# A graph network's last stage on VectorE alone, with beta added in the first layer

**Profile.** The page is one execution under the profiler, slowest core; times in us unless marked ns, Lnnn a source line. Parts: engine busy times, 40 slices in busy tenths (PEclk is TensorE's granted clock), DMA queues, the critical chain, the costliest instruction groups (busy, mean ns, idle before and its releaser), DMA issues. The chain is left out here.

```text
span 3543.8 us, 71899 instructions
## 1 busy us (share of the span) xinstructions
PE 2723.6 (77%) x10748; PEld 1345.2 (38%) x10749; DVE 2476.8 (70%) x4728; ACT 1855.2 (52%) x7107; POOL 2334.5 (66%) x2872
## 2 busy tenths in 40 slices
PE   5757777777877778788888888888888888888650
PEld 3634444444444444333333333333333333333220
DVE  5664444454444444488888888888888888888989
ACT  2601212111211111388888888888888888888130
POOL 0147776677767677377777777777777777777435
PEclk9968898889888988999999999999999999999985
DMA  4413333334433334588888888888888888888528
GB/s 124 132 46 112 116 111 111 111 111 117 117 106 114 112 103 123 169 271 274 275 279 268 276 266 280 275 278 275 276 276 274 277 271 276 273 275 273 184 79 213
DMA packets 268026, 699.86 MB, mean 197 GB/s; under 512 B 41836, under 2 KB 88636, under 8 KB 267792
## 3 DMA queue, kind: packets, MB, share of 16 engines
q0 software_dynamic: 163328, 547.48, 49.0%
q1 hardware_dynamic: 104464, 150.31, 13.9%
HBM read 617.39 MB, written 80.24 MB: 197 GB/s over the span
## 5 line engine op out<-in xcount | busy, mean ns | idle before, releaser
L904 ACT ACTIVATE arena<-arena 128x64 f32<-128x64 f32 x5104 | 1269.1, 334 | 15.1
L736 POOL DMA_INDIRECT arena<-xg_rows,gather_rows x928 | 889.9, 959 | 528.7 <-issue 233.4
L748 POOL DMA_INDIRECT arena<-kv_rows,gather_rows x928 | 906.6, 977 | 499.7 <-issue 440.1
L1443 PE MATMUL bank<-arena 128*128 x1856 | 922.5, 620 | 310.6 <-DVE arena L1229 226.8
L1229 DVE TENSOR_TENSOR arena<-arena,bank 128x1024 f32<-128x1024 f32 x464 | 566.1, 1220 | 271.8 <-PE bank L1443 147.4
L1443 PEld LDWEIGHTS bank<-arena 128*128 128x128 f32 x1856 | 315.5, 189 | 743.3 <-issue 743.3
L1397 PE MATMUL bank<-arena 128*128 128x512 f32 x1176 | 549.3, 626 | 21.7 <-DVE arena L1175 14.5
L1242 DVE TENSOR_REDUCE arena<-arena 128x16 f32<-128x1024 f32 x464 | 561.5, 1210 | 0.0
L1182 DVE SCALAR_TENSOR_TENSOR arena<-arena,att,bank 128x128 f32<-128x128 f32 x464 | 159.4, 344 | 563.2 <-PE bank L1409 399.2
L1462 PE MATMUL bank<-arena 128*64 128x260 f32 x3712 | 517.8, 398 | 9.4 <-DVE att L1220 8.6
L1409 PE MATMUL bank<-arena 128*128 128x128 f32 x1856 | 344.4, 329 | 209.2 <-DVE arena L1182 150.5
(11 more groups left out here) (161 smaller groups left out, 1847.9 us busy)
## 6 DMA issues: line engine op xcount, KB each, us to landing
kv_rows<-arena SPq DMA_DIRECT2D x49, 512.0 KB
arena<-in_x_dram SPq DMA_DIRECT2D x96, 256.0 KB, 2.9
arena<-xg_rows,gather_rows POOLq DMA_INDIRECT x928
arena<-kv_rows,gather_rows POOLq DMA_INDIRECT x928
x_rows<-arena SPq DMA_DIRECT2D x98, 128.0 KB
h_rows<-arena SPq DMA_DIRECT2D x98, 128.0 KB
q_rows<-arena SPq DMA_DIRECT2D x49, 256.0 KB
arena<-q_rows SPq DMA_DIRECT2D x98, 128.0 KB
```

What stands on the lines that cost most here:

```text
L736: pool.indirect_dma_start(out=xg_in[:, 2 * it.r + t, :], out_offset=None, in_=xg_dram, in_offset=bass.IndirectOffsetOnAxis(ap=gather_rows[ ...
L748: pool.indirect_dma_start(out=kv_in[:, it.r % RING, t, :], out_offset=None, in_=kv_dram, in_offset=bass.IndirectOffsetOnAxis(ap=gather_row ...
L904: last = nc.scalar.activation(message[:, it.r % RING, t, h, 0:DH], kv_in[:, it.r % RING, t, D + h * DH:D + (h + 1) * DH], ACT.Copy, scale= ...
L1443: last = nc.tensor.matmul(bank[:, 2 * (it.r % 2) + t, :], onehotT[:, it.r % 2, t, :], q_ring[:, bass.ds(windows[t] % QR * D, D)], start=Tr ...
```

**Timings so far.**

| | before |
|---|---|
| median of 3 runs | 3554.66 us (3554.0 to 3554.68) |
| profiled execution, its own time | 3545.5 us |
| its span | 3543.8 us |
| busy: TensorE, VectorE, ScalarE, GpSimd | 2723.6, 2476.8, 1855.2, 2334.5 us |
| 1500 to 3250 us (attention edges): DMA share, GB/s | 0.84, 275 |
| 3450 to 3500 us (`finish`): VectorE, GpSimd busy | 49.27, 32.09 us of 50 |
| 3450 to 3500 us: DMA share, GB/s | 0.83, 221 |
| `attend`'s multiplication (line 1270), mean of one | 679 ns |
| matmul of the sums for the mean (line 1477), mean of one | 636 ns, 96 of them |

**Reference program.**

```python
h = jnp.maximum(_layernorm(x, axis=-1), 0.0)
x = x + _L0_gnn_ref(h, edge_index, edge_weight, W_gcn, b_gcn, W_fc, b_fc)
h = jnp.maximum(_layernorm(x, axis=-1), 0.0)
x = x + _L1_gnn_ref(h, edge_index, virt_h, virt_edge_index, Wq, Wk, Wv, bn_gamma, bn_beta)

# the end of _L1_gnn_ref:
h = x + h_attn                                   # x here: the layer's input
mean = jnp.mean(h, axis=0)
var = jnp.mean(jnp.square(h - mean), axis=0)
return (h - mean) * jax.lax.rsqrt(var + 1e-05) * bn_gamma + bn_beta
```

**Modification.** GpSimd does nothing in the last stage any more. In `attend`, VectorE does all 49 additions of h1, not every second one, and it issues the next block's multiplication ahead of a block's addition. In `finish` it likewise issues the next block's scaling first. Beta is added in the first layer: VectorE writes x1 + beta over the block's x, and that is stored in x1's place. So the next block's x is loaded only when these stores have landed. The ring of x1 rows read back has 16 blocks instead of 8, with loads 13 blocks ahead instead of 5. Beta lies, once loaded, where the rows of W_fc were. Besides, the five semaphores that engines count up behind some waits become one, `go`.

```diff
+XROWS = 16
+XAHEAD = 13
+        beta_b = w_fc_rows.rearrange("p k n -> p (k n)")
-        x1_in = c.take(ROWS, D)
+        x1_in = c.take(XROWS, D)
-        beta_b = c.take(HD)
...
         # sync engine, first layer
+            sp.wait_ge(fcT_in_psum, 1)
+            sp.dma_start(beta_b, beta.rearrange("(a n) -> a n", a=1).broadcast_to([P, D])).then_inc(beta_in, 16)
             def step1(turn, place):
-                it = Item(turn, place, 1, NB)
-                if it.exists:
-                    it.wait(sp, x1_ready, back=1)
-                    sp.dma_start(used(x, it.n, x_in), node_rows(x, it.n)).then_inc(x_back, 16)
                 it = Item(turn, place, 0, NB)
                 if it.exists:
+                    it.wait(sp, x1_with_beta)
                     it.wait(sp, h1_ready)
                     for w in range(2):
                         nodes = slice(w * WINDOW, (w + 1) * WINDOW)
-                        for to, frm in ((x1_dram, x1), (h1_dram, h1)):
+                        for to, frm in ((x1_dram, x_in), (h1_dram, h1)):
                             sp.dma_start(...).then_inc(rows_stored, 16)
+                it = Item(turn, place, 1, NB)
+                if it.exists:
+                    it.wait(sp, rows_stored, back=1, per=64)
+                    sp.dma_start(used(x, it.n, x_in), node_rows(x, it.n)).then_inc(x_back, 16)
...
         # sync engine, last loop
             def step_y(turn, place):
-                it = Item(turn, place, 5, NB, ROWS)
+                it = Item(turn, place, XAHEAD, NB, XROWS)
                 if it.exists:
-                    it.wait_ring(sp, y_stored, 32, back=1)
+                    old = Item(turn, place, XAHEAD - XROWS, NB, RING * 4)
+                    if not old.fixed or old.n >= 0:
+                        sp.wait_ge(y_stored[old.r % RING], old.turn * 128 + (old.r // RING + 1) * 32)
                     sp.dma_start(x1_in[:, it.r, :], node_rows(x1_dram, it.n)).then_inc(x1_back[it.r], 16)
...
         # GpSimd
-            run_steps(pool, NB, 0, 0, attend_odd, ROWS)
-            run_steps(pool, NB, 2, 0, bias2, ROWS)
...
         # VectorE, end of first_residual
+                nc.vector.tensor_tensor(x_in, x1, beta_b, ALU.add).then_inc(x1_with_beta, 1)
...
         # VectorE, last stage
             def attend(turn, place):
+                it = Item(turn, place, 1, NB, ROWS)
+                if it.exists:
+                    ...
+                    it.wait(dve, with_h, back=RING)
+                    nc.vector.tensor_tensor(square[:, it.r % RING, :].rearrange("p (h d) -> p h d", h=HEADS), v,
+                                            rz.unsqueeze(2).broadcast_to([P, HEADS, DH]), ALU.mult).then_inc(attended, 1)
                 it = Item(turn, place, 0, NB, ROWS)
...
-                if it.r % 2 == 0:
+                if it.exists:
                     it.wait_ring(dve, h1_back, 16)
                     it.wait(dve, attended)
-                    nc.vector.tensor_tensor(row(it), part, h1_in[:, it.r, :], ALU.add).then_inc(with_h[0], 1)
+                    nc.vector.tensor_tensor(row(it), square[:, it.r % RING, :], h1_in[:, it.r, :], ALU.add).then_inc(with_h, 1)
...
             def finish(turn, place):
-                it = Item(turn, place, 0, NB, ROWS)
-                nc.vector.tensor_tensor(row2(it), row2(it), both(scale_b), ALU.mult).then_inc(scaled, 1)
-                it.wait(dve, scaled)
-                it.wait(dve, x1_biased)
-                nc.vector.tensor_tensor(x1_in[:, it.r, :], row(it), x1_in[:, it.r, :], ALU.add).then_inc(y_ready, 1)
+                it = Item(turn, place, 1, NB, XROWS)
+                if it.exists:
+                    nc.vector.tensor_tensor(row2(it), row2(it), both(scale_b), ALU.mult).then_inc(scaled, 1)
+                it = Item(turn, place, 0, NB, XROWS)
+                if it.exists:
+                    it.wait(dve, scaled)
+                    it.wait_ring(dve, x1_back, 16)
+                    nc.vector.tensor_tensor(x1_in[:, it.r, :], row(it), x1_in[:, it.r, :], ALU.add).then_inc(y_ready, 1)
```

More of the change, by code:

```diff
@@ L337, in build_program @@
         w_qkv_in = sem("w_qkv_in")
[L338 to L342, removed]
+        go = sem("go")
         class NodeSems:
@@ L380, in build_program @@
         x1_ready = sem("x1_ready")
+        beta_in = sem("beta_in")
+        x1_with_beta = sem("x1_with_beta")
         q_evacuated = sem("q_evacuated")
@@ L411, in build_program @@
         norm_in = sem("norm_in")
-        z_ready = sem("z_ready")
         h1_back = [sem(f"h1_back{r}") for r in range(ROWS)]
-        x1_back = [sem(f"x1_back{r}") for r in range(ROWS)]
+        x1_back = [sem(f"x1_back{r}") for r in range(XROWS)]
         attended = sem("attended")
-        with_h = [sem(f"with_h{n}") for n in ("_even", "_odd")]
+        with_h = sem("with_h")
         mean_summed = sem("mean_summed")
-        mean_ready = sem("mean_ready")
         centered = sem("centered")
@@ L424, in build_program @@
         bn_std_ready = sem("bn_std_ready")
-        x1_biased = sem("x1_biased")
         scaled = sem("scaled")
         y_ready = sem("y_ready")
-        y_stored = [sem(f"y_stored{r}") for r in range(ROWS)]
+        y_stored = [sem(f"y_stored{r}") for r in range(RING)]
         block = ctx.enter_context(nc.Block())
@@ L496, in halves_of @@
             return rows.rearrange("(s d) (w f) -> s d w f", s=2, w=2)
-        def wait_with_h(engine, it, back=0):
-            if not it.fixed or it.n >= back:
-                engine.wait_ge(with_h[it.r % 2], it.turn * (ROWS // 2) + (it.r // 2 + 1 - back // 2))
         def slot_finish(engine, it):
@@ L563, in step0 @@
                     it.wait(sp, n0.h_ready, back=RING)
-                    sp.sem_inc(sp_go, 1)
+                    sp.sem_inc(go, 1)
                     sp.dma_start(used(x, it.n, xt[:, it.r, :]), node_rows(x, it.n)).then_inc(n0.x_in[it.r], 16)
@@ L576, in _ @@
             sp.sem_inc(kv_free, 1)
+            sp.wait_ge(fcT_in_psum, 1)
+            sp.dma_start(beta_b, beta.rearrange("(a n) -> a n", a=1).broadcast_to([P, D])).then_inc(beta_in, 16)
             def step1(turn, place):
+                it = Item(turn, place, 0, NB)
+                if it.exists:
+                    it.wait(sp, x1_with_beta)
+                    sp.sem_inc(go, 1)
+                    it.wait(sp, h1_ready)
+                    sp.sem_inc(go, 1)
+                    for w in range(2):
+                        nodes = slice(w * WINDOW, (w + 1) * WINDOW)
+                        for to, frm in ((x1_dram, x_in), (h1_dram, h1)):
+                            sp.dma_start(halves_of(to, it.n)[:, :, w, :].rearrange("s d f -> d s f"),
+                                         frm[nodes].rearrange("d (s f) -> d s f", s=2)).then_inc(rows_stored, 16)
                 it = Item(turn, place, 1, NB)
                 if it.exists:
-                    it.wait(sp, x1_ready, back=1)
-                    sp.sem_inc(sp_go, 1)
+                    it.wait(sp, rows_stored, back=1, per=64)
+                    sp.sem_inc(go, 1)
                     sp.dma_start(used(x, it.n, x_in), node_rows(x, it.n)).then_inc(x_back, 16)
-                it = Item(turn, place, 0, NB)
-                if it.exists:
[L586 to L589, removed]
-                        for to, frm in ((x1_dram, x1), (h1_dram, h1)):
-                            sp.dma_start(halves_of(to, it.n)[:, :, w, :].rearrange("s d f -> d s f"),
-                                         frm[nodes].rearrange("d (s f) -> d s f", s=2)).then_inc(rows_stored, 16)
                 it = Item(turn, place, -1, NB)
@@ L633, in _ @@
                 sp.wait_ge(q_loaded, 16 * (w + 1))
-                sp.sem_inc(sp_go, 1)
+                sp.sem_inc(go, 1)
             sp.wait_ge(att_added, TS)
[L638 to L642, removed]
+            for half in range(2):
+                sp.dma_start(gamma_b[half * WINDOW:(half + 1) * WINDOW, :],
+                             gamma[half * HD:(half + 1) * HD].rearrange("(a n) -> a n", a=1).broadcast_to([WINDOW, HD])
+                             ).then_inc(norm_in, 16)
             def step_h(turn, place):
@@ L646, in step_h @@
                 if it.exists:
-                    wait_with_h(sp, it, back=ROWS)
-                    sp.sem_inc(sp_go, 1)
+                    it.wait(sp, with_h, back=ROWS)
+                    sp.sem_inc(go, 1)
                     sp.dma_start(h1_in[:, it.r, :], node_rows(h1_dram, it.n)).then_inc(h1_back[it.r], 16)
@@ L667, in step_y @@
                             low = it.n * P
-                            sp.dma_start(out[low:low + WINDOW, cols], frm[:, 0, :]).then_inc(y_stored[it.r], 16)
-                            sp.dma_start(out[low + WINDOW:N, cols], frm[0:WT, 1, :]).then_inc(y_stored[it.r], 16)
+                            sp.dma_start(out[low:low + WINDOW, cols], frm[:, 0, :]).then_inc(y_stored[it.r % RING], 16)
```

(53 more changed lines are left out.)

17 lines of the change are left out of this document (removed).

**After the run.** Faster: a run takes 0.99% less time than it did.

The changed kernel took 3520.44 us (median of 4 runs, 3515.16 to 3536.53) against 3554.67 us for the kernel before beside it: a ratio of 0.9901, with a 95% interval of 0.9876 to 0.9927, which is 34 us or 1% faster. Its profiled execution has a span of 3521.4 us.

What follows compares the result with a forecast made beforehand. It took VectorE, slowed by GpSimd, to pace the last loop, and the sync engine's issuing after the change. 3554.66 - 19 (last loop) - 5 (loop before it), with zero for the first layer, gave about 3531 us; range 3520 to 3545.

Steps and rivals of the forecast that it cites:

- The loop that adds h1: In `attend`, all 49 additions on VectorE at 0.69 us: from 72 us to 49 x 1.37 = 67 us, 5 us gained.
- TensorE's 62 us: TensorE's time in the loop that adds h1, set against VectorE's 67 us there after the change.
- The last loop's gain: In `finish`, VectorE's 109 us without GpSimd's slowing, then sync engine issuing at about 2.0 us a block: 90 us, 19 gained.
- The transfers: In the last loop, DMA engines filled to a share of 0.83 at 2.34 us a block: 1.94 us of work.
- The longer ring: Thirteen blocks instead of five loaded before the last loop, so some 8 loads leave it; counted within the 19 us.
- Beta in the first layer: One added VectorE operation of 0.69 us per block, 34 us in all, hidden while VectorE idles at block ends: zero cost.
- The way to slower: The added first-layer operation isn't hidden at block ends: 34 us lost against 24 gained, 3565 us; slower given 0.04.

**Why the prediction was right in its direction and too small in its size.**

I forecast 3531 us, in a range of 3520 to 3545 us. Measured were 3520.44 us and a ratio of 0.9901 to the kernel before, that is 34 us gained where I summed 24. Taken from the 3554.66 us that I started from, that ratio is 3519.5 us, at the fast end of the range and just out of it. The main cause of the measured time is the last stage alone: its three loops took 239.9 us in the trace of before and 205.4 us in that of after, 34.5 us less. In steps that build on each other these are 10.4 us for taking GpSimd's work out (with the semaphores put together, which no run priced alone), 5.3 us for VectorE running one operation ahead, 14.9 us for the sync engine's store loop becoming a program without a loop, and 3.9 us for the 8 loads that the longer ring takes ahead (5.1 us in the last loop itself, less what the other two loops vary). Each step is the difference of two kernels' traces (239.9, 229.5, 224.2, 209.3, 205.4 us), and carries the 1.7 us by which the middle loop varies. The shares hold for this order only: with the store loop written out in the kernel before and GpSimd's work kept, the last loop took 114.5 us, and nothing was gained.

- **The loop that adds h1: the step that failed, a term of the sum mis-sized.** It alone makes 8 of the 10 us that the forecast was short. I put it at 72 us before and 67 us after, 5 us gained; it took 74.0 and 60.6 us, 13.4 gained. I had added up the lengths of VectorE's operations, 0.68 + 0.69 = 1.37 us a block. But operations that do not wait for each other started 0.60 us apart, though each is shown 0.68 us long, so a block took 1.20 us. With the look-ahead taken back the loop took 67.6 us, which is the 67 that I forecast for the kernel that has it: I had given the look-ahead no price, and it was worth 7.0 us there. TensorE's 62 us were a bound of the same kind, lengths added up; its 96 matmuls with a mean of 636 ns were busy for only 49.4 us in the kernel before, since they overlap too.
- **The last loop's gain: 19 us forecast, 19.2 measured, by a step that was wrong.** I held that VectorE, standing still while GpSimd adds, sets the pace before, and that the sync engine could issue a block in 2.0 us once that ended. The first half holds in part. VectorE does stand still: with GpSimd adding on a scratch tile beside the changed kernel, an operation of VectorE took 1.52 us instead of 0.68 and the kernel went back to 0.9980 of before. But VectorE was not alone in setting the pace, and the second half does not hold: the sync engine's instructions do add up to 1.40 + 0.37 us with gaps that I took for 0.2 us together, but a block of the loop took 2.36 to 2.42 us, so the gaps were some 0.6 us. With the ring of x1 rows kept at 8 blocks and GpSimd gone, the loop took 112.8 us, against 113.3 us before. It became 2.0 us a block only because rings of 16 leave a single turn of 49 blocks, so that the program was written out. With the ring of 8 and that loop alone written out it took 99.2 us. That the change wrote this program out as well was not foreseen, so the agreement of 19 with 19.2 is luck. The transfers, which I had put at 1.94 us of work a block, were not the limit: at 2.0 us a block the DMA share was 0.89, which is 1.78 us.
- **The longer ring** of x1 rows I had credited with 8 loads fewer in the loop. Measured, these were worth 5.1 us of it (99.2 against 94.1 us), and the distance of the loads as such is not seen to matter.
- **Beta in the first layer costs nothing, as forecast.** The last normalization of that layer began at 1444.8 and 1447.7 us in the two traces without the added operation, and between 1437.9 and 1448.7 us in the six with it, where 49 operations of 0.69 us would have added 34 us had they been in the way. The way to slower that I had named, 3565 us, did not come.
- **The middle loop**, which I had left out, went from 52.6 to 50.7 us, and was 49.0 to 50.7 us in all kernels without GpSimd's additions of beta beside its start.

What stays open is why the loop's issuing takes 0.42 us a block more than the same program written out: the register instructions of the loop and the longer gaps come together, and were not taken apart. Besides, each step rests on one trace of each kernel.

**What to carry to other kernels.**

An engine that shows no idle time can still be waiting: VectorE's operations of 1.6 us beside GpSimd were 0.68 us of work. Before a limit is lifted, look for the next engine's pace in the rows of that very loop, from the start of one block to the start of the next, not by adding up lengths: it may be just as slow, and then only lifting both gains. A ring's length can decide whether a queue's program is a loop or is written out, so when a ring is changed, compare the issuing engine's rows as well as the loads.

**What the runs showed of the hardware that was not expected.**

- The sync engine issued two stores and a load every 2.0 us with constant addresses and every 2.42 us in a loop with addresses from registers, although the load itself was shorter there (0.37 against 0.53 us). With nothing else changed, the last loop took 99.2 us with the one and 112.8 us with the other.
- An operation of VectorE on 128x512 f32 that waits for the operation just ahead started 0.72 us behind it, against 0.60 us without that wait. The Trainium skill, VectorE: DVE Perf Modes, section The DRAIN you can't avoid, reports eight copies in the same time with a semaphore after each as with one at the end; here, where the next operation waits on the semaphore, the measurement differs: it starts 0.12 us later.
